# A transformer layer on one core: the first attention group begun in the projection stage, and the order of the products in the attention stage

**Profile.** How to read it: one execution, slowest core, us unless ns; L and a number is a source line. 1 busy time by engine, 2 the same in 40 slices (tenths; PEclk the granted TensorE clock), 3 DMA queues, 4 the chain that set the end, 5 groups by cost and what they waited for, 6 DMA issues and landing times. The chain is left out here.

```text
span 1120.1 us, 24092 instructions
## 1 busy us (share of the span) xinstructions
PE 991.4 (89%) x9852; PEld 696.6 (62%) x9852; DVE 715.5 (64%) x1644; ACT 435.9 (39%) x946; POOL 251.9 (22%) x304
## 2 busy tenths in 40 slices
PE   5996499999999967889999999999999868947997
PEld 4885255556555546577776868586777747744443
DVE  4565357767667774478787878878787858341332
ACT  1121135675666662243444434253444425200110
POOL 0434736556555320000000000000000000012553
PEclk9998799999999977899999999999999978756999
DMA  4382301111100110010101010010100122164541
GB/s 149 114 322 80 116 23 43 65 65 49 62 20 20 59 57 22 1 39 1 58 1 58 2 34 26 1 58 1 58 1 21 47 105 77 76 250 162 166 154 39
DMA packets 27824, 75.68 MB, mean 68 GB/s; under 512 B 4606, under 2 KB 9150, under 8 KB 25664
## 3 DMA queue, kind: packets, MB, share of 16 engines
q1 hardware_dynamic: 20256, 53.12, 13.2%
q0 software_dynamic: 5152, 12.59, 3.5%
q10 hardware_dynamic: 2304, 8.39, 1.9%
HBM read 56.79 MB, written 22.81 MB: 71 GB/s over the span
## 5 line engine op out<-in xcount | busy, mean ns | idle before, releaser
L1040 ACT ACTIVATE aw_cT<-aw_psum_av 32x256 f32<-32x256 f32 x128 | 80.2, 626 | 32.2 <-PE aw_psum_av L956 31.1
L2239 PE MATMUL ex_psum_y<-ex_We,ex_gT 128*128 x184 | 85.0, 607 | 0.0
L582 POOL TENSOR_TENSOR aw_wtent<-aw_tent,aw_e 128x800 f32<-128x800 f32 x32 | 49.4, 1544 | 126.6 <-DVE aw_e L578 125.3
L1391 POOL COPY fw_x<-fw_x 128x1024 f32<-128x1024 f32 x4 | 4.2, 1040 | 295.8 <-DMA xh_scr<-fw_x 295.8
L1721 PE MATMUL fw_psum_front<-all_even,all_aWq 128*128 128x256 f32 x256 | 62.9, 395 | 7.0 <-PEq L245 7.0
L1721 PE MATMUL fw_psum_front<-all_even,all_aWk 128*128 128x256 f32 x256 | 61.2, 382 | 0.1
L1721 PE MATMUL fw_psum_front<-all_even,all_aWv 128*128 128x256 f32 x256 | 60.6, 385 | 0.0
L925 PE MATMUL ld_psum_kv<-all_xWv,aw_c 128*128 128x512 f32 x128 | 58.8, 602 | 0.0
L468 PE MATMUL pj_psum_q<-pj_hT,pj_Wq 128*128 128x256 f32 x256 | 58.8, 389 | 0.0
L925 PE MATMUL ld_psum_kv<-all_xWv,all_even 128*128 128x512 f32 x128 | 58.5, 601 | 0.0
L1721 PEld LDWEIGHTS fw_psum_front<-all_even,all_aWq 128*128 128x128 f32 x256 | 49.0, 197 | 14.6 <-issue 7.5
(11 more groups left out here) (283 smaller groups left out, 2166.6 us busy)
## 6 DMA issues: line engine op xcount, KB each, us to landing
ex_We<-expert SPq DMA_DIRECT2D x1, 8192.0 KB, 22.7
aw_craw<-ctx SPq DMA_DIRECT2D x8, 704.0 KB, 4.4
pj_x<-x_tok SPq DMA_DIRECT2D x8, 512.0 KB, 3.8
q_scr<-pj_QT ACTq DMA_DIRECT2D x8, 512.0 KB, 2.8
aw_Qr<-q_scr SPq DMA_DIRECT2D x8, 512.0 KB, 3.3
c_scr<-aw_cT ACTq DMA_DIRECT2D x8, 512.0 KB, 3.2
all_wide<-c_scr SPq DMA_DIRECT2D x8, 512.0 KB, 5.2
all_wide<-x_lb SPq DMA_DIRECT2D x8, 512.0 KB, 5.8
```

What stands on the lines that cost most here:

```text
L582: return eng.tensor_tensor(self.wtent[:], self.tent[r][:], bc(self.e[:].rearrange("p u k -> p (u k)"), 2, self.wr), ALU.mult)
L1040: mm = nc.scalar.activation(cT[t.p][rows].rearrange("p c (q b) -> p b c q", b=BG)[:, 2 * j:2 * j + 2], ps_av[rows, :, :, hq * L:(hq + 1) * ...
L1391: nc.gpsimd.tensor_copy(x2[:], x1[t.p][:]).then_inc(kept.sem, 1)
L2239: mm = nc.tensor.matmul(ps_y[:, r % 2, :], gT[r % 2][:, c, :], We[:, bass.ds(which, 1), c, :].rearrange("p o d -> p (o d)"), start=(c == 0 ...
```

**Starting point.**

| what | us |
|---|---|
| time, median of 3 (lowest, highest) | 1122.31 (1120.6, 1123.0) |
| the profiled execution: its time, its span | 1121.87, 1120.1 |
| busy in the span: TensorE, VectorE, ScalarE, GpSimd | 991.4, 715.5, 435.9, 251.9 |
| flag written (L444), start | 114.36 |
| first transfer behind the branch issued | 115.86 |
| first scores of the attention stage (L937) | 141.72 |
| first and last context copy (L1040), start | 171.0, 423.4 |
| one context copy (four to a pair), median | 0.627 |
| sums of one pair (L592 to L597), 249.59 to 252.00 | 2.4 |
| one key product in the steady stretch (L913, from 287.67) | 2.53 |

**Reference program.**

```python
K = ctx @ Wk.T + bk;  V = ctx @ Wv.T + bv          # 16 heads of 32
Q = layernorm(x) @ Wq.T + bq
off = Q @ Woff.T + boff                             # 5 offsets for each head and query
ix = position(mod(ref + off + loc, length))         # fractional position in ctx
sk, sv = 0.5 * linear_interpolation(K, V at ix)
attn = softmax(sum(Q / sqrt(32) * sk))              # over the 5
x = x + (sum(attn * sv)) @ Wo.T + bo
```

**Change tried.** The buffers and counters that both stages need move into a class `Early`, opened ahead of the projection. In the projection stage: context rows of groups 0 and 1 and queries of group 0 are loaded, GpSimd clears, reorders (groups 0 and 1) and spreads (group 0), TensorE makes all keys of group 0 around the positions of the last group, and its first two values behind the flag's matmul; ScalarE and VectorE copy them out. In the attention stage every pair has the order transposes, values, context product, scores, keys; keys have one bank of `ps_kv` and values the other; the context product is made for each head alone (32 columns, 32 output rows), so that its result lies packed and one copy takes it out; reorders and spreads have other places in GpSimd's order.

```diff
@@ project_phase, gpsimd: by_head
                 copy.then_inc(off_done.sem, 1)
+                if t.r in (2, NG - 3, NG - 2, NG - 1):
+                    pool.wait_ge(off_done.sem, off_done.at(t.r, 1))
+                if t.r == 2:
+                    early.clear(pool)
+                if t.r in (NG - 3, NG - 2):
+                    early.reorder(pool, t.r - (NG - 3))
+                    pool.wait_ge(early.cw_done.sem, early.cw_done.at(t.r - (NG - 3), 1))
 
             rounds(pool, NG, by_head)
+            pool.wait_ge(early.blank.sem, early.blank.at(0, 1))
+            early.spread(pool, 0)
@@ project_phase, vector
             nc.vector.tensor_copy(k["flag"], ps_l[0:1, 256:257]).then_inc(flag_done.sem, 1)
+            for j in range(2):
+                dve.wait_ge(early.v_ps.sem, early.v_ps.at(0, j + 1))
+                nc.vector.tensor_tensor(early.V[:, j, :], ps_t[:, j, :], k["weights"]["xbv"][:], ALU.add).then_inc(early.v_cp.sem, 1)
+            dve.wait_ge(early.v_cp.sem, early.v_cp.at(0, 2))
@@ project_phase, tensor
             rounds(pe, NG, group, 1)
+            pe.wait_ge(w_in.sem, w_in.at(0, 16 * (1 + len(k["weights"]))))
+            early.keys(pe, ps_t[:, 0, :], 0, 0)
+            early.keys(pe, ps_t[:, 1, :], 0, 1)
             by_part(Round((NG - 1) // 2, (NG - 1) % 2))
+            pe.wait_ge(early.zero.sem, early.zero.at(0, 4))
+            for e in range(2, KC):
+                pe.wait_ge(early.k_cp.sem, early.k_cp.at(0, e - 1))
+                early.keys(pe, ps_t[:, e % 2, :], 0, e)
             pe.wait_ge(bad_done.sem, bad_done.at(NG, 1))
 
             nc.tensor.matmul(ps_l[0:1, 256:257], bad[:, NG:NG + 1], k["ones"], start=True, stop=True).then_inc(bad_ps.sem, 1)
+            for j in range(2):
+                pe.wait_ge(early.k_cp.sem, early.k_cp.at(0, KC - 1 + j))
+                early.values(pe, ps_t[:, j, :], 0, j)
@@ new, class Early
+    def reorder(self, pool, r):
+        pool.wait_ge(self.c_in.sem, self.c_in.at(r, 16))
+        if r >= 2:
+            pool.wait_ge(self.v_ps.sem, self.v_ps.at(r - 1, 0))
+        self.nc.gpsimd.tensor_copy(self.cw[r % 2][:, :, :, 0:W],
+                                   self.craw[:].rearrange("p c (m b) -> p c b m", b=BG)).then_inc(self.cw_done.sem, 1)
...
@@ attend_window_phase, gpsimd: group
                     elif not last:
                         difference(t.next(), j + 2 - PAIRS)
+                    if j == 0 and t.r == 0:
+                        pool.wait_ge(diff.sem, diff.at(0, 3))
+                        early.reorder(pool, 2)
+                        pool.wait_ge(cw_done.sem, cw_done.at(2, 1))
+                    if j == PAIRS - 1 and runs(t, 3):
+                        pool.wait_ge(diff.sem, diff.at(t.r + 1, 2))
+                        early.reorder(pool, t.r + 3)
+                        pool.wait_ge(cw_done.sem, cw_done.at(t.r + 3, 1))
                     if j == 1 and runs(t, 2):
-                        reorder(t.next().next())
-                    if j == 2 and runs(t, 2):
-                        pool.wait_ge(diff.sem, diff.at(t.next().r, 1))
-                        spread(t.next().next())
+                        pool.wait_ge(diff.sem, diff.at(t.r, PAIRS))
+                        pool.wait_ge(s_ps.sem, s_ps.at(t.r + 1, 0))
+                        early.spread(pool, t.r + 2)
@@ attend_window_phase, vector: group
                 softmax(t, 2)
                 scores(t, 3)
                 weights(t, 2)
+                if more:
+                    values(n, 1)
                 softmax(t, 3)
                 if more:
-                    enter(n)
+                    scores(n, 0)
...
                 if more:
+                    values(n, 2)
                     softmax(n, 0)
+                    scores(n, 1)
                     values(n, 3)
-                    scores(n, 1)
@@ attend_window_phase, tensor: context
-                pe.wait_ge(av_cp.sem, av_cp.at(t.r, j))
-                for u in range(U):
-                    b, g = u % 2, u // 2
-                    rows = slice(b * 64, b * 64 + W)
-                    mm = nc.tensor.matmul(ps_av[:, b, g, :], V[t.p][rows, j, g * P:(g + 1) * P], AT[rows, g, :],
-                                          start=True, stop=True)
+                pe.wait_ge(av_cp.sem, av_cp.at(t.r, j - 1))
+                for g in range(KC):
+                    for b in range(2):
+                        rows, to = slice(b * 64, b * 64 + W), (j % 2 * KC + g) * L
+                        for hq in range(HQ):
+                            one = slice(hq * HD, (hq + 1) * HD)
+                            mm = nc.tensor.matmul(ps_av[one, b, to:to + L], V[t.p][rows, j, g * P + hq * HD:g * P + (hq + 1) * HD],
+                                                  AT[rows, g, hq * L:(hq + 1) * L], start=True, stop=True)
@@ attend_window_phase, tensor: group (the order before is in the listing above)
+                n, more, far = t.next(), runs(t, 1), runs(t, 2)
+                for j in range(PAIRS):
+                    turn(t, j)
+                    if more:
+                        values(n, j)
...
+                    context(t, j)
...
+                    if j == 0 and more:
+                        scores(t, 3)
+                    elif more:
+                        scores(n, j - 1)
+                    if far:
+                        keys(n.next(), j)
+
             first, second = Round(0, 0), Round(0, 1)
-            for e in range(KC):
-                keys(first, e)
-            values(first, 0)
             scores(first, 0)
-            values(first, 1)
+            values(first, 2)
             scores(first, 1)
-            values(first, 2)
+            keys(second, 0)
             values(first, 3)
-            for e in range(KC - 1):
+            for e in range(1, KC - 1):
                 keys(second, e)
             scores(first, 2)
             keys(second, KC - 1)
@@ attend_window_phase, scalar: context
-                for hq in range(HQ):
-                    rows = slice(hq * HD, (hq + 1) * HD)
-
-                    mm = nc.scalar.activation(
-                        cT[t.p][rows].rearrange("p c (q b) -> p b c q", b=BG)[:, 2 * j:2 * j + 2],
-                        ps_av[rows, :, :, hq * L:(hq + 1) * L], ACT.Copy)
-                mm.then_inc(av_cp.sem, 1)
+                half = slice(j % 2 * KC * L, (j % 2 + 1) * KC * L)
+                nc.scalar.activation(cT[t.p][:].rearrange("p c (q b) -> p b c q", b=BG)[:, 2 * j:2 * j + 2],
+                                     ps_av[:, :, half].rearrange("p b (c q) -> p b c q", c=KC), ACT.Copy).then_inc(av_cp.sem, 1)
```

More of the change, by code:

```diff
@@ L291, in settle, with project_phase @@
         eng.sem_inc(self.passed, 1)
-def project_phase(nc, a, k):
+def project_phase(nc, a, k, early):
     with ExitStack() as ctx:
@@ L344, in _ @@
             rounds(sp, NG, lambda t, last: load(t), 2)
+            early.load_context(sp, 0)
             for name, w in k["weights"].items():
@@ L348, in _ @@
                 sp.dma_start(w[:], src).then_inc(w_in.sem, 16)
+            sp.wait_ge(q_out[0].sem, q_out[0].at(1, 0))
+            early.load_queries(sp, 0)
+            early.load_context(sp, 1)
             sp.wait_ge(w_in.sem, w_in.at(0, 16 * (1 + len(k["weights"]))))
@@ L353, in _ @@
             m.start(pool)
+            early.m.start(pool)
             def by_head(t, last):
@@ L416, in group @@
                 offsets(t)
+                if t.r == 3:
+                    nc.vector.memset(early.Qblk[0][:], 0.0).then_inc(early.blank.sem, 1)
                 if has_prev:
@@ L526, in _ @@
             rounds(act, NG, group)
+            for e in range(KC):
+                act.wait_ge(early.k_ps.sem, early.k_ps.at(0, e + 1))
+                nc.scalar.activation(early.K[:, e], ps_t[:, e % 2, 0:W * BG].rearrange("p (b m) -> p b m", b=BG),
+                                     ACT.Identity, bias=k["weights"]["xbk"][:, e:e + 1]).then_inc(early.k_cp.sem, 1)
+            act.wait_ge(early.k_cp.sem, early.k_cp.at(0, KC))
             for q in q_out:
@@ L704, in copied, with __init__, load_context, load_queries @@
         act.sem_inc(self.hT_done.sem, 1)
+class Early:
+    def __init__(self, nc, ctx, a, k):
+        self.nc, self.a, self.k = nc, a, k
+        m = self.m = Mem(nc, ctx, "er")
+        self.craw = m.sb("craw", [P, KC, W * BG])
+        self.cw = [k["even"][:].rearrange("p (c b m) -> p c b m", c=KC, b=BG), m.sb("c1", [P, KC, BG, 64])]
+        self.Qblk = [k["wide"][:].rearrange("p (c b n) -> p c b n", c=KC, b=BG), m.sb("Qb1", [P, KC, BG, P])]
+        self.Qraw = m.sb("Qr", [P, KC, GT])
+        self.K, self.V = m.sb("K", [P, KC, BG, W]), m.sb("V", [P, PAIRS, D])
+        self.A = m.sb("A", [P, 2 * KC, 64])
+        self.c_in, self.q_in = m.count("c_in", 16), m.count("q_in", 16)
+        self.q_spread, self.zero, self.cw_done = m.count("q_spread"), m.count("zero"), m.count("cw")
+        self.blank = m.count("blank")
```

(157 more changed lines are left out.)

21 lines of the change are left out of this document (7 added, 14 removed).

**Predicted.** TensorE was taken to bound the attention stage. From 1122 us: head -18, context product -13, wait for the reorder +17.5, projection +1, tail -2, giving 1107 us, range 1093 to 1117.

**Effect.** Faster: a run takes 0.98% less time than it did.

| kernel | us, median (lowest to highest, runs) | ratio to the kernel before, 95% interval |
|---|---|---|
| before, in the same session | 1123.07 (1120.6 to 1124.4, and one run of 1715.4; 20 runs) | 1 |
| changed | 1111.47 (1103.97 to 1118.35, 20 runs) | 0.9902, 0.9886 to 0.9919 |

The change makes the kernel 11.6 us faster. Its own times spread over 14 us, where 19 of the 20 runs of the kernel before lie within 4. The changed kernel's times go with TensorE's mean granted clock: 0.937 to 0.939 in the runs of 1104 to 1106 us, 0.926 to 0.928 in those above 1116. The profiled execution took 1118.35 us, the slowest of the twenty, so what the clock costs stands out in it.

A forecast was written before the change was run, and what follows sets the result against it.

The forecast's parts named there:

- the tail: End of the attention stage: claimed to be shorter and to save 2 us, with ScalarE's fewer context copies off the path.
- the six full groups: Attention stage: 6 × 2.2 = 13 us gained by the context product, against 17.5 us lost to TensorE idling in five groups.
- The head: Start of attention: group 0's key products go into projection-stage waits; 18 us saved, none from the first two value products.
- The cost to the projection: Projection stage: the clears and reorders put into it may cost 1 us.
- The context product: Each attention pair: 64 small matmuls instead of 16 wide save 0.4 us; with last waits closed, a group takes 31.5 us.
- the step behind it: Attention stage: TensorE, busy 39.52 of 40 us, is the bound, so its shorter context product shortens each group by 2.2 us.
- The wait: Ahead of transposes after GpSimd's reorder behind pair 3: TensorE idles 3.5 us in each of five groups, 17.5 us lost.
- The four steps: Between transposes, 11.4 us: value product ends 4.2 us in, then reorder 2.75, weighing 1.55, sums 2.4; TensorE's own work 7.9.
- If GpSimd's wait were hidden: Case for the reorder in the attention stage: its wait for the value product turns out hidden; time 1091 us, no chance given.

**Why the prediction was right.**

The forecast was 1107 us, with 1093 to 1117 as the range; 1111.47 was measured. The direction and the large terms were right; that the sum came out so near is luck in part, because the misses in it went opposite ways. In the traces the tail saved 4.7 us more than forecast, and at the higher clock the six full groups would have come out 3.6 us better than forecast (6 x 31.2 + 5 x 3.27 = 203.6 us against 202.7 before, +0.9 where +4.5 was forecast); the fall of the clock, which the sum did not have, took 7.0 us back at the median and 13.0 in the traced execution, whose six groups lasted 216.6.

What made the kernel faster is the early head and the narrow context product in its new order; what kept it to 11.6 us is a wait of 3.27 us a group behind GpSimd's reorder, with the slow clock after it. With the reorder moved behind the first weighing of a group, the kernel took 1092.9 us: some 18.6 us of the gain had been given back there.

- The head, "18 us saved", less 1 for the projection: right in mechanism and, at the higher clock, in size. With the head put back behind the branch the kernel took 1128.65 us, 17.2 more. The first transposes came at 164.01 us before, at 147.09 and 148.32 in the traces of two kernels with this same head (the one with the reorder moved, and the one with the waits filled by useless products), and at 151.10 in the slow traced execution, where value products behind the flag and behind the branch ran at the lower clock. The cost to the projection, put at 1 us for clears and reorders, was 1.5 too low, and came from another copy: the flag came 2.5 us later (116.88, not 114.36). GpSimd spreads the queries just while VectorE works on the last positions, and three operations of VectorE took 0.97, 1.12 and 1.04 us instead of 0.24, 0.33 and 0.32. The Trainium skill, "SBUF — State Buffer", section "Who interferes with whom", has GpSimd and some VectorE operations share a pair of ports that one of them holds for a whole instruction; the trace agrees, here and with the reorder moved, where a sum of VectorE took 2.49 us instead of 0.33 and ended with the reorder.
- The context product, 0.40 us a pair and 31.5 us a group: right in the changed kernel, where what follows a product starts 0.69 instead of 1.09 us after it and pairs without the wait are 7.8 us apart, so 31.2 for four. But the step behind it, that such a saving is won because TensorE is the bound, fails: the same product in the old order gave 1122.63 us against 1122.36 for the kernel before, because TensorE then idled 1.4 to 2.2 us at a time, 10 us between 150 and 400 us, in or behind rows of small matmuls. In the new order with the reorder moved, where value and key products stand between the rows, putting the wide product and its four copies back cost 11.1 us. The even order is what makes the small product worth its time, and the prediction had not seen that.
- The wait, "TensorE idles 3.5 us in each of five groups: 17.5 us lost": right, five waits of 3.27 us, 16.4 in all, for the reason given, that the reorder waits for the value product and the weighing waits behind the reorder. The four steps that were named for the 11.4 us from one pair's transposes to the next add up to 10.9 (4.2, 2.75, 1.55 and 2.4); 11.2 was measured (247.23 to 258.46).
- What failed is the size of that term: it left out the clock. Behind the wait TensorE ran at the lower level, 4.97 to 6.10 us for a value product of 3.60. With the idle time filled by useless products, and nothing else changed, the kernel took 1104.5 us: 7.0 less. The changed kernel's spread of 14 us fits the same origin, since four runs of the filled one lie within 5.
- The tail, "saves 2": 6.7 by the traces, where the last two groups up to the first product of the next stage lasted 61.8 us before and 55.1 in the changed kernel. The last group's fourth context product had stood behind the transposes of the stage that follows (at 419.42) and now stands ahead of them (413.60). In the new order with the reorder moved, this stretch took 58.9 us with the wide product and its four copies put back, and 55.2 with the small one; so about 3 of the 6.7 us go with the order and 3.7 with the small product and its single copy, which the forecast had held to be off the path.

If GpSimd's wait were hidden, the prediction had said, the time would be 1091; with the reorder moved it was 1092.9. That is close by luck too: the wait was not hidden there but down to 1.36 us, and the tail saved more than was counted.

**What to carry to other kernels.**

A copy that waits for a buffer to come free must not stand in an in-order engine's stream ahead of work that the bound engine needs next: one weighing moved in front of it was worth some 18.6 us here. When TensorE waits, count the slow products behind the wait as well as the wait; a run with the gap filled by useless work tells the two apart (7.0 us for the clock here). Before a wide matmul is cut into many small ones, look at what stands beside them: the same cut, with the single copy that came with it, was worth nothing between other small matmuls and 11 us between long ones.

**What the runs showed of the hardware.**

Long rows of small matmuls made TensorE idle with no releaser in the profile: 6 times between 150 and 400 us where the small product stood in the old order (two rows of 64, four transposes and another row of 64 follow each other there), 14 times where the product was issued twice and 128 and 64 stood in a row in every pair, up to 2.3 us each. With 64 and 64 between long products in every pair there was none.

The traces' records of single DMA packets show what it waited for. On the queue marked "instruction" that carries 16384 bytes a packet, one packet began 2.2 to 3.2 us before the end of each of these 20 idle times, and TensorE went on 1.25 to 1.6 us after that packet had landed; the 3.2 us are where the packet itself took longest (1.74 us). The queue moved 80 packets before, 92 with the small product and 108 with it issued twice: 12 for 3072 more instructions (half of them weight loads) and 16 for another 4096, so 256 to a packet. An estimate from these numbers: 128 small matmul instructions with their 128 weight loads use up a packet in 1.4 us (64 took 0.69), and the next one came no sooner than 2.2 us after it began. So the supply of instructions ran dry; this is read from 20 cases out of 20, and no run changed the fetch alone. The Trainium skill, "Runtime: NRT & Kernel Launch", section "Instruction fetch mechanics", says that code comes in blocks of 16 KiB and that fetching is mostly hidden; the size agrees (1.31 MB in 80 packets), but in these rows it was not hidden.

A wait of 3.3 us did not always bring the clock down by the same amount: the value products behind the five waits of the traced execution took 4.97, 5.29, 6.10, 6.08 and 6.07 us, and with the head put back behind the branch, the first of them took 3.60 behind a wait of 3.26. Behind the five waits of 1.36 us, with the reorder moved, and the five of 0.7 us left with the waits filled, all took 3.60. This would explain why the same program took from 1104 to 1118 us; only its slowest execution was traced.
